# One set of attention probabilities in four, not two, turned through the score banks, with new engine orders, in a six-node attention kernel

## What was changed

IN_PLACE goes from 2 to 1: of every four units one is turned in its ps_score bank and three through ps_turn, where it was two and two. The lists of all four engines are new, and so are the places of the weight preparation (PREP_AT) and of one part of the DMA order of the first job (SP_STEPS). The same steps are done, in the same number. In stage 0 of chain 1 the units now run in the order 0 to 7 (they ran 4 to 7, then 0 to 3).

```diff
@@ ORDERS["pe"]: lines 1 to 5
-        S1/10 cross_out/01 T4/10 T5/10 T6/10 S0/10 turn/01 T7/10 v/00 k/01 k/02 T0/10 qh/01 T1/10 T2/10 T3/10 S0/01
-        M/10 cross_out/11 T0/01 v/01 turn/11 T1/01 T2/01 k/11 qh/11 T3/01 k/12 M/01 S0/11 edge/02 node_out/02 v/11
-        T0/11 T1/11 qh/02 v/02 T2/11 S0/02 T3/11 k/03 M/11 edge/12 T0/02 node_out/12 T1/02 k/04 T2/02 qh/12 k/13
-        S0/12 T3/02 v/12 M/02 edge/03 node_out/03 T0/12 T1/12 qh/03 T2/12 v/13 T3/12 S0/03 M/12 edge/13 node_out/13
-        k/14 T0/03 T1/03 qh/13 v/03 T2/03 S0/13 T3/03 v/04 M/03 edge/04 node_out/04 T0/13 T1/13 qh/04 T2/13 v/05
+        S0/10 cross_out/01 T0/10 T1/10 S1/10 turn/01 T2/10 k/01 T3/10 qh/01 T4/10 T5/10 T6/10 T7/10 S0/01 M/10
+        cross_out/11 v/01 T0/01 k/02 T1/01 turn/11 T2/01 k/11 T3/01 qh/11 M/01 S0/11 v/11 edge/02 node_out/02 k/03
+        T0/11 T1/11 qh/02 k/12 T2/11 S0/02 T3/11 v/02 M/11 edge/12 T0/02 node_out/12 T1/02 k/04 qh/12 v/00 T2/02
+        S0/12 T3/02 v/12 M/02 edge/03 node_out/03 T0/12 T1/12 qh/03 v/13 T2/12 S0/03 T3/12 k/13 M/12 edge/13
+        node_out/13 T0/03 T1/03 qh/13 v/03 T2/03 S0/13 T3/03 v/14 M/03 edge/04 T0/13 node_out/04 T1/13 k/14 qh/04
...
@@ ORDERS["pe"]: the end of the job
-        S0/15 T3/05 turn/00 edge/06 M/05 T0/15 node_out/06 T1/15 qh/06 T2/15 S0/06 T3/15 k/16 M/15 edge/16
-        node_out/16 T0/06 T1/06 qh/16 T2/06 S0/16 T3/06 edge/07 M/06 keys/00 last_out/07 T0/16 T1/16 turn_back/07
-        q/00 S0/00 T2/16 v/16 T3/16 keys/10 turn/10 T0/00 T1/00 M/16 S1/00 T2/00 edge/17 T3/00 last_out/17 T4/00
-        v/10 T5/00 T6/00 turn_back/17 T7/00 q/10 M/00
+        v/06 T2/05 S0/15 T3/05 k/16 M/05 edge/06 node_out/06 T0/15 T1/15 qh/06 T2/15 S0/06 T3/15 edge/16 M/15 T0/06
+        node_out/16 T1/06 qh/16 T2/06 turn/00 S0/16 T3/06 keys/00 M/06 edge/07 last_out/07 T0/16 T1/16 turn_back/07
+        q/00 T2/16 S0/00 v/16 keys/10 T3/16 T0/00 turn/10 T1/00 M/16 S1/00 T2/00 edge/17 v/10 T3/00 T4/00
+        last_out/17 T5/00 T6/00 turn_back/17 T7/00 q/10 M/00
...
@@ PREP_AT["pe"]
-        1 1 1 1 4 4 5 5 10 10 16 16 46 46 48 48 57 57 58 58 77 77 79 79 91 91 92 92 92 92 99 99 114 114 115 115
+        1 1 4 4 4 4 4 4 5 5 15 15 46 46 57 57 68 68 69 69 76 76 79 79 87 87 110 110 110 110 121 121 121 121 124 124
...
-IN_PLACE = 2
+IN_PLACE = 1
 TURNED = [st._replace(kind="turn_p") for st in UNITS if st.part % G >= IN_PLACE]
```

More of the change, by code:

```diff
@@ L73 @@
-        S0/04 T3/13 k/06 M/13 edge/14 node_out/14 T0/04 T1/04 qh/14 T2/04 v/14 T3/04 S0/14 M/04 edge/05 node_out/05
-        k/05 T0/14 T1/14 qh/05 k/15 T2/14 S0/05 T3/14 v/06 M/14 edge/15 node_out/15 T0/05 T1/05 qh/15 v/15 T2/05
-        S0/15 T3/05 turn/00 edge/06 M/05 T0/15 node_out/06 T1/15 qh/06 T2/15 S0/06 T3/15 k/16 M/15 edge/16
-        node_out/16 T0/06 T1/06 qh/16 T2/06 S0/16 T3/06 edge/07 M/06 keys/00 last_out/07 T0/16 T1/16 turn_back/07
-        q/00 S0/00 T2/16 v/16 T3/16 keys/10 turn/10 T0/00 T1/00 M/16 S1/00 T2/00 edge/17 T3/00 last_out/17 T4/00
@@ new lines @@
+        node_out/13 T0/03 T1/03 qh/13 v/03 T2/03 S0/13 T3/03 v/14 M/03 edge/04 T0/13 node_out/04 T1/13 k/14 qh/04
+        T2/13 v/04 S0/04 T3/13 k/05 M/13 edge/14 node_out/14 T0/04 T1/04 qh/14 k/06 T2/04 S0/14 T3/04 v/15 M/04
+        edge/05 node_out/05 T0/14 T1/14 qh/05 v/05 T2/14 S0/05 T3/14 k/15 M/14 edge/15 node_out/15 T0/05 T1/05 qh/15
+        v/06 T2/05 S0/15 T3/05 k/16 M/05 edge/06 node_out/06 T0/15 T1/15 qh/06 T2/15 S0/06 T3/15 edge/16 M/15 T0/06
+        node_out/16 T1/06 qh/16 T2/06 turn/00 S0/16 T3/06 keys/00 M/06 edge/07 last_out/07 T0/16 T1/16 turn_back/07
@@ L79 @@
+        q/00 T2/16 S0/00 v/16 keys/10 T3/16 T0/00 turn/10 T1/00 M/16 S1/00 T2/00 edge/17 v/10 T3/00 T4/00
+        last_out/17 T5/00 T6/00 turn_back/17 T7/00 q/10 M/00
     """,
     "dve": """
-        X4/10 X5/10 X6/10 D4/10 X7/10 cross_out/01 split/00 D5/10 D6/10 T4/10 T5/10 D7/10 moments/01 normalize/01
-        T6/10 X0/10 X1/10 turn/01 X2/10 D0/10 k/01 X3/10 D1/10 T7/10 D2/10 T0/10 D3/10 T1/10 T2/10 T3/10 X0/01 X1/01
-        k/02 X2/01 R/10 D0/01 cross_out/11 moments/11 D1/01 X3/01 normalize/11 D2/01 T0/01 turn/11 T1/01 D3/01 T2/01
@@ L84 @@
[L84 to L93, removed]
@@ L94 @@
-        T1/16 moments/07 D3/16 normalize/07 X0/00 T2/16 X1/00 X2/00 D0/00 X3/00 T3/16 D1/00 T0/00 T1/00 keys/10
-        D2/00 D3/00 turn/10 X4/00 X5/00 T2/00 R/16 D4/00 X6/00 T3/00 D5/00 X7/00 D6/00 T4/00 D7/00 T5/00 T6/00 T7/00
-        moments/17 normalize/17 R/00
+        X0/10 split/00 X1/10 X2/10 cross_out/01 D0/10 X3/10 D1/10 moments/01 D2/10 T0/10 T1/10 D3/10 normalize/01
+        X4/10 X5/10 turn/01 T2/10 D4/10 X6/10 T3/10 D5/10 X7/10 k/01 D6/10 T4/10 T5/10 D7/10 T6/10 T7/10 X0/01 X1/01
@@ new lines @@
+        X2/01 X3/01 R/10 D0/01 cross_out/11 D1/01 moments/11 T0/01 D2/01 normalize/11 T1/01 k/02 D3/01 turn/11 T2/01
+        T3/01 k/11 X0/11 X1/11 R/01 D0/11 moments/00 X2/11 D1/11 node_out/02 k/03 X3/11 T0/11 D2/11 T1/11 D3/11
+        T2/11 k/12 X0/02 T3/11 X1/02 X2/02 D0/02 X3/02 D1/02 R/11 D2/02 T0/02 node_out/12 k/04 D3/02 T1/02 T2/02
+        X0/12 T3/02 X1/12 X2/12 D0/12 R/02 D1/12 D2/12 X3/12 node_out/03 T0/12 T1/12 D3/12 T2/12 X0/03 T3/12 X1/03
+        moments/10 D0/03 X2/03 X3/03 D1/03 R/12 D2/03 k/13 node_out/13 D3/03 T0/03 T1/03 T2/03 X0/13 T3/03 X1/13
@@ new lines @@
+        normalize/00 D0/13 X2/13 D1/13 R/03 X3/13 D2/13 node_out/04 T0/13 T1/13 k/14 T2/13 D3/13 X0/04 T3/13 X1/04
+        X2/04 D0/04 k/05 D1/04 X3/04 R/13 D2/04 node_out/14 D3/04 T0/04 T1/04 T2/04 k/06 X0/14 T3/04 X1/14 X2/14
+        X3/14 D0/14 D1/14 R/04 node_out/05 D2/14 D3/14 T0/14 T1/14 T2/14 X0/05 T3/14 X1/05 D0/05 X2/05 k/15 D1/05
+        X3/05 R/14 node_out/15 D2/05 T0/05 D3/05 T1/05 T2/05 X0/15 T3/05 X1/15 X2/15 D0/15 split/10 X3/15 R/05 D1/15
+        D2/15 k/16 node_out/06 T0/15 T1/15 D3/15 T2/15 X0/06 T3/15 X1/06 X2/06 D0/06 D1/06 R/15 T0/06 X3/06 D2/06
@@ L97 @@
+        node_out/16 T1/06 D3/06 T2/06 turn/00 X0/16 T3/06 X1/16 keys/00 D0/16 D1/16 X2/16 R/06 X3/16 normalize/10
+        D2/16 T0/16 T1/16 moments/07 D3/16 T2/16 normalize/07 X0/00 X1/00 X2/00 X3/00 D0/00 T3/16 D1/00 keys/10
+        D2/00 T0/00 turn/10 T1/00 R/16 X4/00 D3/00 T2/00 X5/00 D4/00 X6/00 X7/00 D5/00 T3/00 T4/00 D6/00 T5/00 D7/00
+        T6/00 T7/00 moments/17 normalize/17 R/00
     """,
     "act": """
-        X4/10 X5/10 X6/10 X7/10 turn/01 X0/10 v/00 X1/10 X2/10 X3/10 qh/01 M/10 X0/01 X1/01 X2/01 X3/01 v/01 turn/11
@@ L100 @@
[L100 to L104, removed]
@@ L105 @@
-        qh/16 X0/16 X1/16 M/06 X2/16 last_out/07 X3/16 q/00 X0/00 X1/00 v/16 X2/00 X3/00 turn/10 M/16 X4/00 X5/00
+        X0/10 X1/10 X2/10 X3/10 turn/01 X4/10 X5/10 X6/10 X7/10 qh/01 X0/01 M/10 X1/01 X2/01 v/01 X3/01 turn/11
+        qh/11 M/01 X0/11 X1/11 v/11 node_out/02 X2/11 X3/11 qh/02 X0/02 X1/02 M/11 X2/02 v/02 node_out/12 X3/02
+        qh/12 v/00 X0/12 X1/12 M/02 v/12 X2/12 node_out/03 X3/12 qh/03 v/13 X0/03 X1/03 M/12 X2/03 node_out/13 X3/03
+        qh/13 v/03 X0/13 X1/13 M/03 v/14 X2/13 node_out/04 X3/13 qh/04 v/04 X0/04 X1/04 M/13 X2/04 node_out/14 X3/04
@@ L106 @@
+        qh/14 X0/14 X1/14 M/04 X2/14 v/15 node_out/05 X3/14 qh/05 v/05 X0/05 X1/05 M/14 X2/05 node_out/15 X3/05
+        qh/15 v/06 X0/15 X1/15 M/05 X2/15 node_out/06 X3/15 qh/06 X0/06 X1/06 M/15 X2/06 node_out/16 X3/06 qh/16
+        turn/00 X0/16 X1/16 M/06 X2/16 last_out/07 X3/16 q/00 X0/00 X1/00 v/16 X2/00 X3/00 turn/10 M/16 X4/00 X5/00
         X6/00 X7/00 last_out/17 v/10 q/10 M/00
@@ L108 @@
     "pool": """
[L109 to L113, removed]
+        D0/10 D1/10 moments/01 D2/10 D3/10 D4/10 D5/10 D6/10 D7/10 D0/01 D1/01 moments/11 D2/01 D3/01 D0/11 split/00
+        D1/11 D2/11 D3/11 D0/02 D1/02 D2/02 D3/02 D0/12 D1/12 D2/12 D3/12 D0/03 D1/03 D2/03 moments/00 D3/03 D0/13
+        normalize/00 D1/13 D2/13 D3/13 D0/04 D1/04 D2/04 D3/04 D0/14 D1/14 D2/14 D3/14 moments/10 D0/05 D1/05
+        normalize/11 D2/05 D3/05 D0/15 D1/15 D2/15 split/10 D3/15 D0/06 normalize/01 D1/06 D2/06 D3/06 D0/16 D1/16
+        D2/16 moments/07 D3/16 D0/00 D1/00 D2/00 normalize/07 D3/00 D4/00 D5/00 D6/00 D7/00 moments/17 normalize/17
         normalize/10
@@ L180 @@
     "pe": """
-        1 1 1 1 4 4 5 5 10 10 16 16 46 46 48 48 57 57 58 58 77 77 79 79 91 91 92 92 92 92 99 99 114 114 115 115
+        1 1 4 4 4 4 4 4 5 5 15 15 46 46 57 57 68 68 69 69 76 76 79 79 87 87 110 110 110 110 121 121 121 121 124 124
     """,
     "dve": """
-        1 1 1 1 3 3 6 6 8 8 12 12 22 22 22 28 33 34 34 34 83 83 86 86 100 100 101 101 131 131 131 131 132 132 148
-        148 149 149 149 149 149 149 161 161 178 178 178 178 179 179 207 207
+        2 2 2 2 5 5 7 7 7 7 8 8 8 8 12 12 32 33 34 34 84 84 101 103 114 115 116 120 128 128 128 128 129 129 143 143
+        175 175 175 175 175 175 190 190 190 190 190 190 191 191 200 205
     """,
     "act": """
-        0 0 0 0 1 1 1 1 3 3 4 4 8 8 9 9 13 13 13 13 34 34 34 35 43 43 44 44 57 57 57 57 58 58 67 67 67 67 67 67 67
-        67 74 74 84 84 84 84 84 84 98 98
```

(4 more changed lines are left out.)

## The computation

```python
x = x + tanh(g_xattn) * xattn(layernorm(x), ctx, ctx)     # |i - j| <= 64 kept, 16 heads of 16
x = x + tanh(g_ffn) * ffn(layernorm(x))

# ffn: nodes = {-1: inputs}
for c in range(6):
    nsrc = min(c + 1, 5)
    snode = c - nsrc
    q = ew[c, 0] * (nodes[c - 1] @ We[eq] + be[eq])
    k = ew[c, 1] * (nodes[snode] @ We[ek] + be[ek])
    v = ew[c, 2] * (nodes[snode + nsrc // 2] @ We[ev] + be[ev])
    o = mha(q, k, v, Wq[c], Wk[c], Wv[c], Wo[c])          # 8 heads of 32, softmax over 128 keys
    nodes[c] = act_w[c] * o + q
# out = layernorm(nodes[5]) * ln_g + ln_b
```

## Baseline

| | |
|---|---|
| median of three runs | 1618.84 us (1617.7 to 1619.36) |
| profiled execution, its own time | 1619.36 us |
| its span in the trace | 1617.2 us |
| TensorE busy | 1477.7 us (91%), 17376 matmuls |
| VectorE / ScalarE / GpSimd busy | 1127.1 (70%) / 1093.5 (68%) / 665.9 (41%) |
| matmuls of the turning (L1075), ps_score and ps_turn | 151.8 and 163.8 us |

### Its profile

One profiled execution on the slowest core, in us unless ns is written; L12 is line 12 of the kernel. 1 busy time (PEld: TensorE's weight loads), 2 busy tenths in 40 slices (PEclk: granted clock), 3 DMA queues, 4 the chain that ended last, 5 costly groups with the idle time before them and its releaser, 6 DMA issues.

```text
span 1617.2 us, 44674 instructions
## 1 busy us (share of the span) xinstructions
PE 1477.7 (91%) x17376; PEld 1337.1 (83%) x17376; DVE 1127.1 (70%) x2598; ACT 1093.5 (68%) x4968; POOL 665.9 (41%) x647
## 2 busy tenths in 40 slices
PE   6889999899988999889998999979998899989996
PEld 5789888799878998789886998879987899878985
DVE  5766577777677767776677766777767776776665
ACT  4656676577766776667776677657776677766774
POOL 2423235434453334533345434544346333453334
PEclk9999999999999999999999999999999999999999
DMA  7323433133322422223322333223332242212320
GB/s 235 131 100 118 144 128 96 46 101 117 119 60 73 132 83 89 73 85 107 119 74 59 119 110 98 84 63 102 102 117 66 60 132 94 81 51 82 104 79 14
DMA packets 54851, 155.47 MB, mean 96 GB/s; under 512 B 6385, under 2 KB 15217, under 8 KB 54641
## 3 DMA queue, kind: packets, MB, share of 16 engines
q1 hardware_dynamic: 54640, 152.63, 29.5%
HBM read 132.68 MB, written 19.92 MB: 94 GB/s over the span
## 4 chain that ended last, share of the span: by engine, by line
PE 58%; ACT 24%; DVE 8%; issue 4%; POOL 4%; SPq 1%; DMA 0%; POOLq 0%; ACTq 0%; DVEq 0%
ACT probs L723 18%; PE ps_proj L909 17%; PE ps_score L1065 8%; PE ps_proj L915 8%; PE ps_out L1092 6%; PE ps_turn L1075 5%; PE ps_proj L924 4%; POOL probs L642 3%; PE ps_score L1075 3%; DVE neg_max L878 3%; PE ps_score L1055 2%; ACT o_t L732 2%; PE ps_proj L929 2%; DVE probs_t L890 2%; ACT node_t L677 2%
## 5 line engine op out<-in xcount | busy, mean ns | idle before, releaser
L642 POOL TENSOR_TENSOR probs<-probs,inv_sum 128x512 f32<-128x512 f32 x512 | 531.1, 1042 | 872.0 <-DVE inv_sum L883 871.8
L723 ACT ACTIVATE probs<-ps_score,neg_max 128x128 f32<-128x128 f32 x2048 | 728.6, 399 | 207.5 <-DVE neg_max L878 206.8
L723 ACT ACTIVATION_READ_ACCUMULATOR probs<-ps_score,neg_max 128x1 f32 x2048 | 488.7, 239 | 0.0
L878 DVE TENSOR_REDUCE neg_max<-ps_score 128x4 f32<-128x512 f32 x512 | 334.7, 678 | 75.6 <-PE ps_score L1065 75.3
L909 PE MATMUL ps_proj<-node_t,w_in 128*128 128x256 f32 x1536 | 226.0, 289 | 10.6 <-ACT node_t L677 4.7
L890 DVE COPY probs_t<-ps_turn 128x512 f32<-128x512 f32 x256 | 174.8, 683 | 66.1 <-PE ps_turn L1075 63.6
L909 PEld LDWEIGHTS ps_proj<-node_t,w_in 128*128 128x128 f32 x1536 | 195.8, 189 | 21.4 <-ACT node_t L677 8.7
L1075 PE MATMUL ps_score<-ident,probs 128*128 128x128 f32 x1024 | 151.8, 279 | 38.6 <-POOL probs L642 36.7
L1075 PE MATMUL ps_turn<-ident,probs 128*128 128x128 f32 x1024 | 163.8, 283 | 19.4 <-DVE probs_t L890 10.9
L890 DVE COPY probs_t<-ps_score 128x512 f32<-128x512 f32 x256 | 169.7, 673 | 15.7 <-PE ps_score L1075 14.7
L883 DVE RECIPROCAL inv_sum<-row_sum 128x4 f32<-128x4 f32 x512 | 87.8, 173 | 120.5 <-ACT probs L723 116.9
(11 more groups left out here) (107 smaller groups left out, 2149.0 us busy)
## 6 DMA issues: line engine op xcount, KB each, us to landing
w_in<-w_in_dram SPq DMA_DIRECT2D x126, 512.0 KB, 4.4
w_out<-w_out_dram SPq DMA_DIRECT2D x84, 512.0 KB, 4.0
w_in_dram<-w_in SPq DMA_DIRECT2D x18, 512.0 KB, 3.6
w_out_dram<-w_out SPq DMA_DIRECT2D x12, 512.0 KB, 4.6
ctx_t<-ctx_t_dram SPq DMA_DIRECT2D x16, 256.0 KB, 4.6
x_in<-x_dram SPq DMA_DIRECT2D x16, 256.0 KB, 2.7
out_dram<-result SPq DMA_DIRECT2D x16, 256.0 KB, 3.3
probs_t<-we_t_dram SPq DMA_DIRECT2D x13, 256.0 KB, 4.1
```

Source lines behind the costliest of these rows:

```text
L642: nc.gpsimd.tensor_tensor(p, p, bcast(inv_sum[:, u % 4, :], G, SEQ), ALU.mult).then_inc(signal["scaled"], 1)
L723: last = nc.scalar.activation(probs[:, u % PROBS, i, :], ps_score[j][:, i * SEQ:(i + 1) * SEQ], ACT.Exp, bias=neg_max[:, u % 4, i:i + 1], ...
L878: nc.vector.tensor_reduce(neg_max[:, u % 4, :], ps_score[j][:].rearrange("p (i k) -> p i k", i=G), AX_X, ALU.max, negate=True).then_inc(si ...
```

## Expected

TensorE was taken to bound the kernel, so only its idle time could move: 2 to 2.5 us more a job, about 2 and 0.8 less, making -0.5 a job, -4 in all; 1615 us predicted, range 1594 to 1639.

## Timing with the edit

Run time went up by 1.2%.

The changed kernel takes 1637.8 us (median of four runs, 1637.5 to 1639.5) against 1618.3 us (median of four, 1617.7 to 1619.4): slower, ratio 1.0121 (95% interval 1.0105 to 1.0137), 19.6 us more. One execution among the experiments (new orders, old bank rule) ran in a slow state, at a mean granted clock of 0.554, took 2394.4 us and is left out.

A forecast was written before the change was run, and what follows sets the result against it.

The forecast's parts named there:

- The bound: Whole span: TensorE bounds the kernel, busy 91% of the span, and the change leaves its matmuls as they are.
- its 140 us of idle time: TensorE, all 8 jobs: only this idle time, some 17 us a job, can move; it lies in stage 0 and at job ends.
- That the bank rule costs or gives little by itself: Turning one unit of four in place instead of two should by itself cost or give little; no separate size given.
- the 10.9 us of waits for copies: TensorE's total wait for copies when turning through ps_turn before the change, taken as showing that one more unit there costs little.
- The estimate that the softmax holds these units up anyway: Stage 0: one more unit on the ps_turn bank arrives no faster than the softmax delivers it, about every 1.6 us.
- the bare row T4 to T7 of chain 1: Stage 0, behind S1/10: these units stand in a row with other work moved away; 2 to 2.5 us more idle a job.
- 2.8 us less elsewhere: Gains a job: about 2 us ahead of T0/01 and turn/11, and about 0.8 us together at the job's end.
- 0.5 us less in all: Sum of the terms per job, -4 us in all, with an uncertainty of 2 to 3 us a job.
- 1.02 us ahead of the next job's first scores: Job end: T2/16 now stands before S0/00, shortening this wait; with turn/00 before S0/16, about -0.8 us together.
- 1.35 us ahead of turn/11: Later in the job: k/02 now stands before turn/11 and removes most of this wait, part of about -2 us.
- that of 0.98 us ahead of T0/01: Later in the job: v/01 now stands before T0/01 and removes most of this wait, part of about -2 us.
- The side that was held for the strongest rival: Bare row and displaced work cost a full 3 us a job, later gains hidden: about 1638 us; chance of slower 0.38.

## Looking back

### Why the prediction was wrong

The prediction was 1615 us (1594 to 1639), a little faster, with 43% for faster and 38% for slower. The measured 1637.8 us lies inside that range near its upper end, but on the other side.

**The bound was right, the account was not.** It said that TensorE bounds the kernel, that its work stays the same, and that so only its 140 us of idle time can move. TensorE did the same 17376 matmuls, its idle time fell to 135 us, and the kernel became 19.6 us slower. Its busy time, taken as fixed, rose by 27 us: partly through a lower clock, and partly by some 1.9 us a job at equal clock.

**The clock had no term, and it is the largest part that an experiment gave back.** In stage 0 TensorE waits for the first softmax units, and behind that wait its granted clock falls to half. Before, most jobs had one such stretch of 3.4 us. With the new order the wait is 2.68 us instead of 2.08, and in most jobs the clock then stays at 0.50 for 6.8 us, with TensorE working through it; a turning, a whole score set and two more groups of turnings fall into it: 32 score matmuls took 2.09 instead of 1.17 us. Jobs of one and the same kernel took 192.8, 193.6 and 195.2 us at granted clocks of 0.99, 0.98 and 0.97. Eight extra matmuls of constants in that wait brought all six middle jobs to 192.7 to 192.9 us, the length of the changed kernel's own best job, and the kernel to 1630.1 us: 7.7 us of the 19.6 are the clock. One stretch of 3.4 us is left in each job, as in most jobs before the change. The profile before showed it (the first four matmuls of a score set, right behind the wait, took 2.06 instead of 1.2 us), and the prediction passed over it. The Trainium skill, "TensorE: Matmul & The Clock Gate", "A second HAM failure mode: psum-queue depth-cycling", tells of short idle times between groups of matmuls that let the clock swing; the runs here agree, since no single wait of TensorE at that place, before or after the change, was longer than 2.7 us.

**The first job had no term either.** The diff moves the weight preparation in all lists, and the prediction summed only the repeated job. In TensorE's new list eight parts of the preparation stand ahead of the first score set, where it was six, and the set starts at 34.4 instead of 28.9 us. With the old prologue and first job put back whole (orders, preparation, DMA order, bank rule) the kernel took 1632.0 us: 5.8 us.

**That the bank rule costs or gives little by itself also failed.** The prediction read the 10.9 us of waits for copies as a property of the bank, while they belonged to the old orders and the old bank rule together. The old orders with only one unit of four in a score bank took 1720.0 us, with 83.2 us of such waits. In the new orders T5, T6 and T7 (the turnings of units 5 to 7 of stage 0) share the bank with nothing in between, and all such waits are 29.0 us. The estimate that the softmax holds these units up anyway was half right: with T5 turned in its score bank the copy waits fell by 23.8 us, the waits for the scaling rose by 15.1 (7.5 to 22.6), and the kernel took 1633.1 us, 4.7 us less.

**What the bank rule is for was not seen.** With one unit of four in place, the second score set of stage 0 no longer waits for the copy of T1. The new orders put it right behind T1 and depend on that: with the old bank rule they took 1665.2 us, and the second set waited 22.2 us for copies.

**The terms of the sum.** The forecast was 2 to 2.5 us more idle time a job in the bare row T4 to T7 of chain 1, 2.8 us less elsewhere, and 0.5 us less in all. Waits of 1.02 us ahead of the next job's first scores and 1.35 us ahead of turn/11 came down to 0.58 and 0.70 us, and that of 0.98 us ahead of T0/01 is gone: together 2.1 us, where 2.8 was forecast for these places and one more. The bare row has waits of 0.88 and 0.88 us, where the row that ran last before, T0 to T3, had one of 0.97 us: 0.8 us more, not 2 to 2.5. But the same happens in the other chain, where the sum had nothing: 0.87 and 0.42 us against 0.16. At equal clock a job came out 1.4 us longer, not 0.5 shorter. Turning T5 in place gets back about half of that; where the other half goes was not isolated. TensorE's idle time in two jobs of equal clock is even 0.5 us shorter after the change (13.3 against 13.9 us), so it lies in time that the profile counts as busy. Between the starts of consecutive matmuls these two jobs have 108 gaps of 0.2 to 0.3 us against 98, 23.1 against 20.6 us in all: short breaks that a matmul's own recorded time (some 0.28 us) covers. What causes each of the added ones wasn't tested.

The side that was held for the strongest rival (the bare row T4/10 to T7/10 and the work pushed from it into filled stages cost 3 us a job, about 1638 us) gave nearly the measured time, but by luck: 3 us a job would be 24 us in eight jobs, or some 1643 us and not 1638, and the bare row carries only a part of the loss. Nor is it to the forecast's credit that the measured time lies inside its range, which reached 20 us to the slower side with no term for the clock or the first job.

**Main cause of the 19.6 us.** The largest is TensorE's low clock behind stage 0's waits (7.7 us, by filling the wait). Beside it stand the rearranged prologue and first job (5.8 us, by putting them back) and turnings queued on one bank (4.7 us, by taking T5 off it). Each was measured alone against 1637.8 us; they sum to 18.2 us, but they weren't tried together, and taking T5 off the bank also changed the low stretches. The traces, whose spans differ by 22.3 us, give a similar picture: 7.7 us up to the end of the first job, and 14.4 us in the six jobs behind it, of which filling the wait took back 6.9 and left 7.5, some 1.3 us a job, of which only a part has a shown cause.

### What to carry to other kernels

Where TensorE bounds a kernel, an order of work is worth its idle time plus what that idle time does to the clock: look at the granted clock and at the duration of one repeated matmul group right behind each wait, and put TensorE work into the longest wait (here it was work that nobody needed; with needed work it wasn't tried). A buffer rule and an order that was made for it are one change; a wait total read under one order says nothing of another. And price the first job by itself when a diff moves one-time work.

### What the runs showed of the hardware

Extra work made the kernel faster: 2.0 us of matmuls whose result nobody reads, in seven of eight jobs, took 7.7 us off. Two of its six runs went further, with a mean clock of 0.995 instead of 0.988 to 0.989, and took 1621.7 and 1622.0 us instead of 1630 to 1632 us. The program and the chip are the same, and the granted clock is the only recorded difference, with 8 us beside it; no trace of these two was kept.

The same instruction lists got different clocks from job to job: in one execution of the changed kernel, the seven repeated jobs were at the lower level for 3.4, 6.8 or 10.2 us each.
